# A transformer layer on eight cores: another order at the beginning, score pieces regrouped, fp32 transposes in the ffn, and bias rows added by transfers

## The diff under test

- Score pieces: eight become six, in groups of 3, 2 and 1; pieces of 128 queries that can be are made 256 wide. `MASKED` says which columns of groups 0 and 1 are masked; VectorE masks each in its own instruction.
- Values: two strips of 64 columns, one a head, in place of four of 32.
- Beginning: FIRST has 14 chunks, eleven of them V; K0 is made in two parts, the first (`first_unit`) in groups of four matmuls that wait for x0's halves each, the second after V0 and V1. The transfers, the turning of wq and the splits follow in the new order. A V waits for each half of the value weights by itself.
- End: xd is transposed in fp32, eight matmuls; the high part is made after the transposition by ScalarE, the low part by VectorE from PSUM and xth. xdh and xdl are gone.
- Both bias rows are added by transfers from SBUF to SBUF with an addition, issued by GpSimd.

```diff
 GROUPS = (
-    ((0, 0, 128, 0), (1, 128, 128, 128), (4, 0, 128, 256), (5, 128, 128, 384)),
-    ((1, 0, 128, 0), (4, 128, 128, 128), (2, 0, 256, 256)),
+    ((1, 0, 256, 0), (0, 0, 128, 256), (5, 128, 128, 384)),
+    ((4, 0, 256, 0), (2, 0, 256, 256)),
     ((3, 0, 256, 0),),
 )
+MASKED = ((128, 512, 0), (0, 128, 384))
...
-FIRST = [("K", 0, 0)] + [("V", 0, j) for j in range(6)] + [("Q", 0, 0), ("K", 0, 1)]
+FIRST = [("V", 0, 0), ("V", 0, 1), ("K", 0, 0)] + [("V", 0, j) for j in range(2, 10)] + [
+    ("Q", 0, 0), ("K", 0, 1), ("V", 0, 10)]
...
-OPENING = [("wk", 0, 0)] + X_ORDER[:4] + [FIRST[0], ("wv", 0, 0), ("wv", 0, 1)]
-for _i, _ev in enumerate(FIRST[1:]):
-    OPENING += [X_ORDER[4 + _i], _ev]
-    if _i == 2:
+OPENING = [("wk", 0, 0)] + X_ORDER[:2] + [("wv", 0, 0), ("wv", 0, 1)] + X_ORDER[2:4]
+for _i, _ev in enumerate(FIRST):
+    OPENING += [_ev] + X_ORDER[4 + _i:5 + _i]
+    if 1 <= _i < 1 + 3:
+        OPENING.append(("turn", 0, _i - 1))
+    if _i == 5:
         OPENING.append(("wq", 0, 0))
...
+        def first_unit():
+
+            w_hi, w_lo = kqw[0][0]
+            bank = bank_of(PJ["K", 0, 0])[:, 0:256]
+            for half in range(2):
+                for w, part in ((w_hi, 0), (w_lo, 0), (w_hi, 1)):
+                    if part:
+                        once(s_xlo, XE["x", 0, half] + 1)
+                    else:
+                        once(s_xhi, XE["x", 0, half] + 1)
+                    once(s_wlo if w is w_lo else s_whi, 1)
+                    for kc in range(4 * half, 4 * half + 4):
+                        o = part * 2048 + kc * 256
+                        e.matmul(bank, w[:, kc * 128:(kc + 1) * 128], xs[:, o:o + 256],
...
             if n == 0:
-                once(s_lo, NEARLY)
+                once(s_lo, NEARLY - 1)
...
-                        for strip in range(4):
-                            v0 = vo + (c % 2) * 128 + 32 * strip
-                            c0 = FROM[j] + strip // 2 * WIDE[j] + col
+                        for h in range(2):
+                            v0 = vo + (2 * (c % 2) + h) * 64
+                            c0 = FROM[j] + h * WIDE[j] + col
...
-            for src, dst in ((xdh, pt[t % 2][0]), (xdl, pt[t % 2][1])):
-                for kc in range(8):
-                    w = slice(kc * 128, (kc + 1) * 128)
-                    ins = e.transpose(dst[:, w], src[t % 2][:, w], identh[:])
+            for kc in range(8):
+                w = slice(kc * 128, (kc + 1) * 128)
+                ins = e.transpose(pt[t % 2][:, w], xd[t % 2][:, w], ident[:])
...
-            if j == 0:
-                e.wait_ge(s_mask, n + 1)
+            if j < 2:
+                e.wait_ge(s_mask, 2 * n + j + 1)
...
         def scale_back(t):
             i = t % 2
             e.wait_ge(s_qa, 8 * t + 8)
-            e.tensor_tensor(s3(xd[:]), s3(tq[i][:]), spread_to(qs[i][:, 32:64], 32),
-                            op=ALU.mult).then_inc(s_qd, 1)
-            e.wait_ge(s_qhi, t + 1)
             if t >= 2:
                 e.wait_ge(s_t, t - 1)
-            sub(xdl[i][:], xd[:], xdh[i][:]).then_inc(s_qlo, 1)
-            e.tensor_tensor(z1[t % 4][:], z1[t % 4][:], bfb[:], op=ALU.add).then_inc(s_zb, 1)
+            e.tensor_tensor(s3(xd[i][:]), s3(tq[i][:]), spread_to(qs[i][:, 32:64], 32),
+                            op=ALU.mult).then_inc(s_qd, 1)
...
         def xt_lo(t):
-            e.wait_ge(s_t, t + 1)
+            e.wait_ge(s_xth, t + 1)
             if t >= 2:
                 e.wait_ge(s_f, 2 * (t - 1))
-            e.tensor_copy(xtl[t % 2][:], pt[t % 2][1][:]).then_inc(s_xtl, 1)
+            sub(xtl[t % 2][:], pt[t % 2][:], xth[t % 2][:]).then_inc(s_xtl, 1)
...
+    @block.gpsimd
+    def _(e):
+
+        def bias_residual(t):
+            e.wait_ge(s_xr[t % 4], 16 * (t // 4 + 1))
+            e.dma_start(out=xr[t % 4][:], in_=bob[:], accum_op=ALU.add).then_inc(s_xb[t % 4], 16)
+
+        def bias_z1(t):
+            e.wait_ge(s_qa, 8 * t + 4)
+            e.dma_start(out=z1[t % 4][:], in_=bfb[:], accum_op=ALU.add).then_inc(s_zb[t % 4], 16)
+
+        e.wait_ge(s_bb, 32)
+        for t in range(4):
+            bias_residual(t)
+        for t in range(NT):
+            if t + 4 < NT:
+                bias_residual(t + 4)
+            bias_z1(t)
...
         load_raw(0)
-        for u, h in ((0, 0), (1, 0), (0, 1), (1, 1)):
-            load_x(u, h)
+        for h in range(2):
+            load_x(0, h)
         load_raw(1)
         load_raw(2)
+        for h in range(2):
+            load_x(1, h)
```

More of the change, by code:

```diff
@@ L326, in build_nc @@
     junk = at(VT + 28672, "junk", [128, D], BF16)
-    xd = at(END, "xd", [128, D])
-    xdh, xdl = [[None, None], [None, None]]
-    xdh[0] = at(END + 4096, "xdh0", [128, D], BF16)
+    xd = [at(p, f"xd{i}", [128, D]) for i, p in enumerate((END, PP + 10240))]
     tq, eq = [[at(p + q, f"{n}{i}", [128, D]) for i, p in enumerate((KQ + 8192, PF))]
               for n, q in (("tq", 0), ("eq", 4096))]
-    xdl[0] = at(W + 32768, "xdl0", [128, D], BF16)
     xth = [at(PP + 2048 * i, f"xth{i}", [128, D], BF16) for i in range(2)]
     xtl = [at(PP + 4096 + 2048 * i, f"xtl{i}", [128, D], BF16) for i in range(2)]
-    xdh[1] = at(PP + 10240, "xdh1", [128, D], BF16)
-    xdl[1] = at(PP + 12288, "xdl1", [128, D], BF16)
     ot = [at(KT + 4096 * i, f"ot{i}", [128, D]) for i in range(2)]
@@ L345, in build_nc @@
     B = []
-    pt = [[enter(B, f"pt_{s}{i}", [128, D], BF16, True) for s in ("hi", "lo")] for i in range(2)]
+    pt = [enter(B, f"pt{i}", [128, D], F32, True) for i in range(2)]
     pff = enter(B, "pff", [128, D], F32, True)
@@ L428, in build_nc @@
     s_qd = sem("xd_done")
-    s_qlo = sem("xd_lo")
     s_xtl = sem("xt_lo")
-    s_xb = sem("xres_biased")
-    s_zb = sem("z1_biased")
+    s_xb = [sem(f"xres_biased{i}") for i in range(4)]
+    s_zb = [sem(f"z1_biased{i}") for i in range(4)]
     blk = nc.Block()
@@ L459, in x_of, with second_unit @@
             return xs[:].rearrange("p (u f) -> p u f", u=NU)[:, u:u + 2, o:o + 256]
+        def first_unit():
[11 more added lines that the diff above has]
+                        e.matmul(bank, w[:, kc * 128:(kc + 1) * 128], xs[:, o:o + 256],
+                                 start=(kc == 0 and w is w_hi and not part), stop=(kc == 7 and part == 1),
+                                 skip_group_check=True)
+        def second_unit(ev):
+            w_hi, w_lo = kqw[0][0]
+            bank = bank_free(ev)[:, 256:512]
+            for kc in range(8):
+                once(s_xlo, XE["x", 1, kc // 4] + 1)
+                w = slice(kc * 128, (kc + 1) * 128)
+                o = 4096 + kc * 256
+                x_hi, x_lo = xs[:, o:o + 256], xs[:, o + 2048:o + 2304]
+                e.matmul(bank, w_hi[:, w], x_hi, start=False, stop=False, skip_group_check=True)
+                e.matmul(bank, w_hi[:, w], x_lo, start=False, stop=False, skip_group_check=True)
+                ins = e.matmul(bank, w_lo[:, w], x_hi, start=False, stop=(kc == 7),
+                               skip_group_check=True)
+            ins.then_inc(s_pj, 1)
         def project_kq(ev):
             name, c, i = ev
+            if ev == ("K", 0, 0):
+                second_unit(ev)
+                return
             k = ("K", "Q").index(name)
@@ L481, in project_v @@
             for kc in range(8):
+                once(s_wlo, RAW_AT["wv", cc, kc // 4] + 1)
                 once(s_xlo, XE["x", j // 2, kc // 4] + 1)
@@ L508, in scores @@
             if n == 0:
-                once(s_lo, NEARLY)
+                once(s_lo, NEARLY - 1)
             qo = qslot(c, b // 2)
-            narrow = [(j, p) for j in (0, 1) for p in GROUPS[j] if p[2] == 128]
-            wide = [(j, p) for j in (1, 2) for p in GROUPS[j] if p[2] == 256]
-            for first, second in zip([wide[1]] + narrow + [wide[0]], [wide[0]] + narrow + [wide[1]]):
+            lone, odd = (2, GROUPS[2][0]), (1, GROUPS[1][1])
+            both = [(j, p) for j in (0, 1) for p in GROUPS[j] if (j, p) != odd]
+            for first, second in zip([lone] + both + [odd], [odd] + both + [lone]):
                 for j, (key, p0, m, col) in (first, second):
@@ L517, in scores @@
                         once(s_exp, 3 * n - 2 + j)
-                if second == wide[1]:
+                if second == lone:
                     e.wait_ge(s_sc1, n + 1)
@@ L530, in scores @@
                             start=(kx == 0 and qx == 0), stop=(kx == 512), tile_position=(r0, 0))
-                if first == wide[1]:
+                if first == lone:
                     ins.then_inc(s_sc1, 1)
-                elif first == second and narrow.index(first) == 3:
+                elif first == (0, GROUPS[0][2]):
                     ins.then_inc(s_sc, 1)
@@ L600, in transpose_xd @@
         def transpose_xd(t):
[L601 removed]
+            e.wait_ge(s_qd, t + 1)
             if t == 0:
[L603 removed]
                 e.wait_ge(s_exp, 3 * NB)
             if t >= 2:
[L606 removed]
```

(11 more changed lines are left out.)

60 lines of the change are left out of this document (20 added, 40 removed).

## What the kernel has to compute

```python
q = _rope_headaxis(x @ Wq.T + bq) / sqrt(64); k = _rope_headaxis(x @ Wk.T + bk); v = x @ Wv.T + bv
# 16 heads of 64; chunks of 256 queries, each against its own and both neighbouring 256 keys
valid = (y >= xq) & (y <= xq + 2 * w) & (kpos >= 0) & (kpos < s)
probs = softmax(where(valid, q @ k3, -inf)); ctx = probs @ v3
x = layernorm(x + ctx @ Wo.T + bo)
# ffn: blocks of 32, scale = max|x| / 7.5, nearest on the fp6 grid, back to fp32
x = layernorm(x + dequant(quant(x)) @ dequant(quant(W)).T + bias)
```

## The kernel as it stood

| | |
|---|---|
| Median of 3 runs | 1286.68 us (1284.96 to 1290.24) |
| The profiled execution | 1299.44 us |
| Span of its slowest core (7), granted clock | 1297.9 us, 0.969 |
| Spans of cores 0 to 6 | 1282.8, 1281.7, 1284.1, 1282.6, 1281.9, 1287.2, 1297.3 us |
| Clock, die 0 and die 1 (median of cores) | 0.985, 0.974 |
| First score matmul of round 0 starts | 56.17 us after the span's start |
| TensorE, VectorE, ScalarE busy | 96%, 70%, 60% |
| Chain that ended last | TensorE 88%, VectorE 5% |
| HBM | 65 GB/s over the span |

### Its profile

One profiled execution on the slowest core, in us unless ns is written; L12 is line 12 of the kernel. 1 busy time (PEld: TensorE's weight loads), 2 busy tenths in 40 slices (PEclk: granted clock), 3 DMA queues, 4 the chain that ended last, 5 costly groups with the idle time before them and its releaser, 6 DMA issues.

```text
span 1297.9 us, 39330 instructions; the slowest of 8 cores (1281.7 to 1297.9 us)
## 1 busy us (share of the span) xinstructions
PE 1242.1 (96%) x16000; PEld 765.2 (59%) x16000; DVE 907.3 (70%) x1378; ACT 775.2 (60%) x1238; POOL 0.2 (0%) x4
## 2 busy tenths in 40 slices
PE   4999999999999999999999999899997999999886
PEld 2567756777665577666567776455553444444433
DVE  3677677767777777677877777456778676676672
ACT  3466666766666767666667667566643444444454
POOL 0000000000000000000000000000000000000000
PEclk9999999999999999999999999899998999999989
DMA  8520212120132211221211100516321312110001
GB/s 269 151 71 27 71 35 83 27 61 17 39 83 75 58 32 31 59 79 33 72 47 43 27 31 19 175 43 237 91 77 51 91 39 82 49 49 33 33 33 49
DMA packets 71731, 86.78 MB, mean 67 GB/s; under 512 B 21888, under 2 KB 55808, under 8 KB 71040
## 3 DMA queue, kind: packets, MB, share of 16 engines
q1 hardware_dynamic: 71552, 84.27, 22.1%
HBM read 59.08 MB, written 25.17 MB: 65 GB/s over the span
## 4 chain that ended last, share of the span: by engine, by line
PE 88%; DVE 5%; issue 3%; ACT 3%; DMA 1%; SPq 0%; DVEq 0%; ACTq 0%
PE pj L471 10%; PE pj L472 10%; PE pj L473 10%; PE sps L527 8%; PE pv L551 8%; PE pj L486 5%; PE pj L487 5%; PE pj L488 5%; PE pff L627 4%; PE pff L629 4%; PE pff L628 4%; PE po L582 4%; PE po L584 4%; PE po L583 4%; PE pv L562 3%
## 5 line engine op out<-in xcount | busy, mean ns | idle before, releaser
L864 DVE TENSOR_TENSOR pl<-pf,ph 128x1024 bf16<-128x1024 f32 (+1 forms) x192 | 201.0, 1047 | 63.3 <-ACT ph L678 61.1
L678 ACT ACTIVATE ph<-pf 128x1024 bf16<-128x1024 f32 (+1 forms) x192 | 175.5, 914 | 66.9 <-DVE pf L930 59.0
L756 ACT ACTIVATE pf<-sps,killb 128x1024 f32<-128x1024 f32 (+3 forms) x248 | 187.4, 811 | 35.4 <-PE sps L527 35.4
L486 PE MATMUL pj<-wv_hi,xs 128*128 128x256 bf16 x608 | 167.8, 276 | 9.5 <-DVE vt L864 5.2
L488 PE MATMUL pj<-wv_hi,xs 128*128 128x256 bf16 x608 | 167.6, 276 | 0.0
L487 PE MATMUL pj<-wv_lo,xs 128*128 128x256 bf16 x608 | 167.6, 276 | 0.0
L471 PE MATMUL pj<-xs,wk_hi 128*128 128x512 bf16 x312 | 120.7, 387 | 13.7 <-DVE xs L864 11.9
L527 PE MATMUL sps<-qt,kt 64*128 64x128 bf16 (+1 forms) x3072 | 119.5, 232 | 1.8 <-DVE kt L971 1.8
L473 PE MATMUL pj<-xs,wk_lo 128*128 128x512 bf16 x312 | 120.4, 386 | 0.0
L472 PE MATMUL pj<-xs,wk_hi 128*128 128x512 bf16 x312 | 120.4, 386 | 0.0
L627 PE MATMUL pff<-wf_hi,xth 128*128 128x512 bf16 x256 | 102.1, 399 | 11.8 <-DVE xtl L1126 6.9
(11 more groups left out here) (127 smaller groups left out, 2100.9 us busy)
## 6 DMA issues: line engine op xcount, KB each, us to landing
xst<-xt SPq DMA_DIRECT2D x20, 512.0 KB, 7.8
xr<-xq SPq DMA_DIRECT2D x16, 512.0 KB, 3.7
out<-ot SPq DMA_DIRECT2D x16, 512.0 KB, 2.6
raw<-wk SPq DMA_DIRECT2D x8, 512.0 KB, 4.1
raw<-wvt SPq DMA_DIRECT2D x8, 512.0 KB, 6.4
raw<-wq SPq DMA_DIRECT2D x8, 512.0 KB, 5.9
raw<-wot SPq DMA_DIRECT2D x8, 512.0 KB, 3.9
wfr<-wf SPq DMA_DIRECT2D x16, 256.0 KB, 5.1
```

Source lines behind the costliest of these rows:

```text
L486: e.matmul(bank[:, 0:256], x_hi, w_hi[:, w], start=(kc == 0), stop=False)
L678: return e.activation(dst, src, AF.Identity, bias=bias, scale=1.0)
L756: ins = e.activation(dst[:, :, p0:p0 + m], src[:, :, p0:p0 + m], AF.Exp, bias=killb[:, key:key + 1], scale=1.0)
L864: sub = lambda o, a, b: e.tensor_tensor(o, a, b, op=ALU.subtract)
```

## On the chip

The kernel now needs 2.5% less time.

The changed kernel takes 1255.5 us (median; 1253.5 to 1451.9 in 4 runs) against 1288.5 us (1285.0 to 1450.6, 4 runs): the ratio is 0.9748, with a 95% interval of 0.9712 to 0.9784. The forecast was 30.3 us less. Its total held. Two of its terms did not, and they missed in opposite directions.

What follows compares the result with a forecast made beforehand. TensorE, busy 1242.1 of 1297.9 us, was taken as the bound, with 46.0 us of waits. Terms 11.2 + 2.3 + 5 + 1 + 0.4 + 8.4 + 2 = 30.3 off the 1286.7 median gave 1256.4 us, range 1243 to 1273.

Steps and rivals of the forecast that it cites:

- opening: Beginning of the kernel: five more V done before the first scores, which start at 58.1 us; gain 11.2 us, bounds 5 and 13.5.
- passage: From attention to the ffn: TensorE's 6.9 us wait for xtl goes, with 1.7 us of lower clock; 8.4 us off.
- transposes: Transposes of xd: sixteen bf16 become eight fp32, 0.896 to 0.872 us, 16 times; 0.4 us off.
- last slots: Slots 13 to 15: 2.4 us won in all, of which TensorE can use about 2; bounds -2 and 10.1.
- merged pieces, with the stalls: Rounds: 2.3 us off for fewer narrow steps in scores and values, plus 5 us off for late instruction fetches.
- wide strips: Values in each round: two 64-column strips for four of 32 run side by side, keeping columns and steps.
- value chunks' bank waits: TensorE's 5.2 us of waits before value chunks in the rounds: 1 us off, bounds -3 to 5.
- Pairs and pieces: Scores and values in 64 rounds: 0.018 us a round off for each of the two, 2.3 us in all.
- Instructions: Rounds: TensorE's instructions coming late cost 9.0 us in all; fewer instructions take 5 us off, bounds 0 and 9.
- Adding transfers: Bias rows: 32 transfers of 512 KB, each landing in 3.7 to 8 us, hidden.
- mask: Rounds: one VectorE mask multiplication of 1.22 us becomes two, covered by idle time; 13 us in all if uncovered.
- More comes: Rival, chance 0.07: all of the last slots' waits and the fetch stall go, 42 us, giving 1245 us.

Runs made afterwards that it cites:

- experiments 1 and 2: Both from the kernel after: values in four strips of 32 columns, 1250.2 us; first group's sums made between values of first and second group, 1268.0 us.
- experiment 3: Kernel before with merged pieces and masks alone, 1270.8 us; kernel after with 32-column values strips and merged pieces issued as two 128-column matmuls, 1253.5 us.
- experiment 5: Kernel after with biases added by VectorE again, 1257.5 us; with bf16 transposes of a split xd again, 1262.4 us; with both, 1265.8 us.

## Review

### Why the prediction was right, and where not

The parts, taken back or done one by one, add up to nearly the whole. Each is known to 1 or 2 us, the merged pieces to about 3.5, and they were measured in different kernels, so that the sums agree to 0.3 us is chance:

```
part                                forecast   measured   by
opening                               11.2        9.6     opening of before
passage, transposes, last slots       10.8       10.7     end of before
merged pieces, with the stalls       2.3+5       15.9     before with merged pieces
wide strips                            0         -4.9     32-wide strips
value chunks' bank waits               1          -       (not taken alone)
sum                                   30.3       31.3     (whole change: 31.6)
```

**Pairs and pieces: the step failed.** "Taking two strips of 64 columns for four of 32 keeps columns and steps, provided that two such strips run side by side" is true of the values and wrong of the round. The strips do run side by side. But the sums behind them stay in strips of 32, so each round holds one passage more between two tilings, at 0.10 us. The term of 2.3 us off became 5.2 us on: 1.9 off for the steps, 7.1 on for the wide strips, of which 6.6 lie at the passage. I had looked only at what a 64-wide strip is beside its neighbour, not at what follows it. The row that could have told stood in the kernel before: from the last matmuls of the scores, tiled by rows, to the first of the values, tiled by columns, it is 0.199 us there and not 0.11 (the median of core 0's rounds). On core 7 the scores of the earlier trace rows end at 239.70 with a matmul of 0.27 us, which so began at 239.43, and the values follow 0.21 us later:

```profile
239.64 0.30 PE L551 MATMUL pv<-ph,vt 128*32 128x128 bf16 x8
```

The Trainium skill, "TensorEngine Tiling (Array Packing)", Key Properties, says that "Changing tiling mode (not just tile) drains the TensorE". By that rule the term would have had the right sign, and experiments 1 and 2 agree with it, at 0.10 us a change. Of the two rules of that page that the forecast took instead, the one on two tiles of 128x64 held, and the one on Fast Weight Load bore on nothing here.

**Instructions: mis-sized.** Taken at 5 us with bounds 0 and 9, it is 15.9 less the steps' 1.9, so 14.0, and 10 at the least by the interval. The bound was too low because it was read from one core and priced the lower clock behind one stall only. Core 0's stalls, with 1.7 us of lower clock behind each of two of them, come to over 10 us; on cores 0 to 3, rounds 48 to 63 hold 7.3 us of stalls and 4.4 of lower clock. Some 2 us more, in rounds 0 to 48, are not placed. That the stalls are late fetches is shown by experiment 3's numbers, and so is that fewer instructions end them. That a full DMA makes them long fits every gap of over 1 us, but no run changed the transfers alone. The Trainium skill, "Runtime: NRT & Kernel Launch", Instruction fetch mechanics, calls the crossing from one block of instructions to the next "mostly hidden". By count the trace agrees, with two to four stalls on a core that fetched 128 packets; these few cost about 12 us all the same.

**Opening: right**, in order and in the start of the scores (57.2 for 58.1), and near in size: 9.6 to 11.6 for 11.2. The first matmul was late by 1.6 us. The wait of 0.8 us for x1 did not come, as its split was done at 19.6 us and not at 21.2. Both were small, as the five V carry the gain.

**Passage: right.** The gap of 6.9 us is gone with the lower clock behind it, and experiment 5 shows in the two parts the two reasons given. **Last slots: right**; with the transposes and the passage it is 10.7 against 10.8. From the second ffn tile's first product to the end, the kernel after needs 284.5 us and that with the whole end of before 286.6 (means of eight cores). The 2.2 us between them stand against 2 for these slots and 0.4 for the transposes. In the place of xdl's wait came one on z, as the loop over ScalarE asked.

**Adding transfers, mask: right** as costs of nothing: in the trace after TensorE waits for no probabilities, and VectorE for no adding transfer. The transfers' medians of 4.7 and 4.9 us lie in the range of 3.7 to 8. **Bank waits:** 4.3 for 5.2 us, and 3.5 for 4.6 in the mean of the cores, so 1 was right. **Rivals:** none came true. "More comes" was nearest in kind: the fetch stalls went wholly, the last slots' waits did not. That the time fell so near the forecast is in part luck: 9 us too little for the instructions stand against 7 us for the passages that were not counted.

### What to carry to other kernels

Count the changes of tiling in a round, not only the matmuls: here a switch between strips of 64 and 32 cost as much as a full step of 256 columns, and a wider strip for half of a sequence added one. Before a stall of TensorE called "issue" is priced, look for it on all cores, add the lower clock behind it, and count how soon 256 instructions are used up and how busy the DMA engines are there; merging matmuls can be worth far more than their columns say. When two helpers are taken off one engine's chain before a gap, their costs add; and once the gap is gone, the engine that closes the loop next (here ScalarE's sums) may be had by a mere reordering.

### What the hardware showed

- The passage between 64- and 32-column strips costs 0.101 us (12.9 us for 128 of them), in either direction; two strips of 64 side by side start 3 or 4 ns apart.
- Fetch stalls: 5.5 to 7.7 us on every core with 16000 matmuls, 1.8 to 3.2 us with 15896 in another schedule, none with 11288. One between two projections (3.8 us) came in a kernel with 13592. They stand only at steps of 256 TensorE instructions, and end 0.9 to 1.7 us behind a 16 KB packet of the instruction queue.
- A DMA from GpSimd's queue that adds 512 KB to SBUF landed in 4.7 to 4.9 us (medians), against 3.7 for the plain load of the same size before, and VectorE waited for none.
